# Routed experts: transposing DMAs for the inner rows of the odd tiles 3 to 31

## What was changed

The odd tiles from 3 to 31 join the tiles whose inner rows go through `hs` and a transposing DMA; the even tiles up to 30, and tiles 1, 69 and 70 stay with PE. The counts that PE, ACT and the DMA semaphores wait for are counted accordingly. Nothing else is changed; the SP and DVE code follows `by_dma` as it stands.

```diff
             BY_DMA, DMA_END = 32, NE - 2
-            by_dma = lambda t: BY_DMA <= t < DMA_END
+            by_dma = lambda t: (BY_DMA <= t or t % 2 == 1) and 3 <= t < DMA_END
+            by_pe_upto = lambda t: sum(not by_dma(u) for u in range(t + 1))
+            dmas_upto = lambda t: sum(by_dma(u) for u in range(t % 2, t + 1, 2))
...
                             if not by_dma(t - 2):
                                 pe.wait_ge(s_hl4, BASE_L + t - 1)
                             else:
-                                pe.wait_ge(s_hT[t % 2], 16 * ((t - 2 - BY_DMA) // 2 + 1))
+                                pe.wait_ge(s_hT[t % 2], 16 * dmas_upto(t - 2))
...
                         if 1 <= t <= NE and not by_dma(t - 1):
-                            act.wait_ge(s_ht4, BASE_T4 + (t if t <= BY_DMA else t - DMA_END + BY_DMA))
+                            act.wait_ge(s_ht4, BASE_T4 + by_pe_upto(t - 1))
...
                         if by_dma(t - 1):
                             act.wait_ge(s_he, t)
-                            if t - 3 >= BY_DMA:
-                                act.wait_ge(s_hT[(t - 1) % 2], 16 * ((t - 3 - BY_DMA) // 2 + 1))
+                            if t >= 3 and dmas_upto(t - 3):
+                                act.wait_ge(s_hT[(t - 1) % 2], 16 * dmas_upto(t - 3))
                             nc.scalar.copy(hs[:, (t - 1) % 2, HI, :], he[:, (t - 1) % 2, :]).then_inc(s_hh4, 1)
```

## The computation

```python
x = x + _L0_xattn_ref(_layernorm(x), ctx_1024, ctx_1024)
# _L0_ffn_ref on _layernorm(x):
logits = jnp.einsum('bsd,de->bse', x, Wr) * SCALE
_, idx = jax.lax.top_k(logits + rb, K)                      # K = 2 of E = 8
w = jax.nn.softmax(jnp.take_along_axis(logits, idx, axis=-1), axis=-1)
h = jnp.einsum('bsd,edh->bseh', x, W1) * jax.nn.silu(jnp.einsum('bsd,edh->bseh', x, W3))   # d = 256, h = 512
expert_out = jnp.einsum('bseh,ehd->bsed', h, W2)
...
# _L1_ffn_ref: dense 256 -> 1024, butterfly(up_weights, 10 stages), gelu, butterfly(down_weights), dense 1024 -> 256
```

## The kernel as it stood

| what | value |
|---|---|
| time, median of 3 runs | 1034.27 us (1031.96 to 1034.97) |
| profiled execution, span | 1030.3 us |
| PE busy | 948.0 us (92%) |
| DVE busy | 690.7 us (67%) |
| POOL busy | 568.0 us (55%) |
| ACT busy | 535.1 us (52%) |
| transposing DMAs of `hT`, issue to landing | 3.1 us median, 4.9 us longest |
| mean granted TensorE clock | 0.982 |

### One profiled run, no edit

How to read it: one execution, slowest core, us unless ns; L and a number is a source line. 1 busy time by engine, 2 the same in 40 slices (tenths; PEclk the granted TensorE clock), 3 DMA queues, 4 the chain that set the end, 5 groups by cost and what they waited for, 6 DMA issues and landing times. The chain is left out here.

```text
span 1030.3 us, 26101 instructions
## 1 busy us (share of the span) xinstructions
PE 948.0 (92%) x9026; PEld 742.8 (72%) x9026; DVE 690.7 (67%) x1618; ACT 535.1 (52%) x1076; POOL 568.0 (55%) x715
## 2 busy tenths in 40 slices
PE   4878888778999899999999999949999999999998
PEld 3656666557888566666666666638989988898897
DVE  5879889858777444444565655468999965556554
ACT  4878888633555233333333333345445437677674
POOL 6878888404775379999999952066566301100000
PEclk9999999989999999999999999969999999999999
DMA  4587666276998565654445465434444212111110
GB/s 123 159 196 173 164 168 155 84 285 209 361 334 294 155 210 173 213 182 161 96 114 126 109 134 125 96 102 130 147 144 141 91 35 79 42 60 44 41 52 32
DMA packets 172869, 147.85 MB, mean 143 GB/s; under 512 B 83952, under 2 KB 156880, under 8 KB 170960
## 3 DMA queue, kind: packets, MB, share of 16 engines
q1 hardware_dynamic: 163520, 111.60, 38.6%
q0 software_dynamic: 9232, 34.67, 10.1%
HBM read 80.03 MB, written 48.10 MB: 124 GB/s over the span
## 5 line engine op out<-in xcount | busy, mean ns | idle before, releaser
L1090 PE MATMUL Ge<-wm,xT 128*128 x426 | 104.2, 381 | 1.9 <-DVE xT L1195 1.0
L1090 PE MATMUL Ye<-wm,hT 128*128 x852 | 104.8, 273 | 0.2 <-DVE hT L1187 0.2
L1090 PE MATMUL Ue<-wm,xT 128*128 x426 | 104.4, 382 | 0.0
L1090 PEld LDWEIGHTS Ye<-wm,hT 128*128 128x128 f16 x852 | 83.2, 98 | 24.1 <-issue 0.5
L1951 ACT ACTIVATE gf<-H,bup,wdesc 128x256 f32<-128x256 f32 x128 | 71.8, 564 | 53.7 <-DVE g L1924 33.0
L1980 PE MATMUL H<-T6s,wm 128*128 128x256 f16 x768 | 94.0, 273 | 2.6 <-PEq L1389 1.6
L392 DVE TENSOR_REDUCE nmx<-S 128x8 bf16<-128x1024 f32 x64 | 78.3, 1224 | 25.5 <-PE S L550 22.6
L1992 PE MATMUL Y<-wm,g 128*128 128x256 f16 x768 | 93.8, 273 | 1.1 <-DVE g L1924 1.1
L1422 POOL DMA_INDIRECT yg<-ys_d,slot x64 | 66.0, 1031 | 48.3 <-DMA ys_d<-ye 30.9
L1924 DVE SCALAR_TENSOR_TENSOR g<-gf,g 128x512 f16<-128x512 f32 x64 | 44.3, 692 | 71.3 <-ACT g L1956 71.3
L1158 ACT ACTIVATE sg<-Ge 128x512 f32<-128x512 f32 x71 | 42.4, 597 | 79.5 <-PE Ge L1090 79.5
(11 more groups left out here) (292 smaller groups left out, 2423.9 us busy)
## 6 DMA issues: line engine op xcount, KB each, us to landing
stage<-in_L_ffn_W_dram SPq DMA_DIRECT2D x24, 512.0 KB, 7.2
xs_d<-zeros SPq DMA_DIRECT2D x36, 256.0 KB, 3.8
ys_d<-ye SPq DMA_DIRECT2D x71, 128.0 KB, 2.0
xe<-xs_d SPq DMA_DIRECT2D x69, 128.0 KB, 2.5
bw<-in_L_ffn_up_weights_dram POOLq DMA_DIRECT2D x7, 1024.0 KB, 6.6
bw<-_L_ffn_down_weights_dram POOLq DMA_DIRECT2D x7, 1024.0 KB, 5.2
xb<-in_x_dram SPq DMA_DIRECT2D x16, 256.0 KB, 3.1
cb<-in_ctx_dram SPq DMA_DIRECT2D x16, 256.0 KB, 3.6
```

Of the source, the lines that this page charges most:

```text
L1090: last = nc.tensor.matmul(bank, left[:, xp, c, :], wm[:, kind, bass.ds(e, 1), wp, c * width:(c + 1) * width], start=i == 0 and c == 0, sto ...
```

## Forecast, written ahead of the run

The prediction took PE to bound the routed-expert stage, with POOL's butterfly matrices limiting the fold of tile 34; +4 us there and +2 us for the clock on 1034.3 us gave 1040.3 us, range 1036.0 to 1043.5.

## Timing with the edit

Change in run time: +0.87%.

The changed kernel takes 1042.39 us (median of 4 runs, 1040.21 to 1043.59) against 1033.55 us for the kernel before beside it: a ratio of 1.0087, 95% interval 1.0073 to 1.0101, so 8.8 us slower. Ratios are taken over fast runs alone, and a run over 1.5% above the fastest of its kernel counts as slow. The profiled execution has a span of 1039.8 us, 9.5 us more than before.

What follows compares the result with a forecast made beforehand.

Steps and rivals of the forecast that it cites:

- Saving on PE: Routed-expert stage: each of fifteen odd tiles saves PE 0.43 us, so PE reaches tile 34's bias fold some 6.5 us earlier.
- POOL is delayed by DVE: Butterflies before the fold: DVE's SBUF subtractions cost POOL 0.34 to 0.45 us per tile, 5 to 7 us in all.
- PE stands idle at the fold for up to 10 us: Bias fold of tile 34: PE waits for POOL's butterfly matrices, ready at 512 to 513.5 us, folding 3 to 5 us later.
- The limit forecast there: Bias fold of tile 34: it also waits for POOL's last addition, at 506.6 us before, so at most 2.0 us can be won.
- Clock loss of 2 us: After the fold's idle stretch: PE runs about 4 us of work at half clock, costing some 2 us more.
- the +4 us at the fold: Forecast sum's first term: PE folds tile 34 later because POOL is late, 3 to 5 us, entered as +4.
- Late transposing DMAs cost nothing: Before tile 34's fold: PE's waits for late transposing DMAs fall inside its idle stretch and cost nothing.
- the 6.5 us: Routed-expert stage: how much earlier PE would reach tile 34's fold without fifteen PE-turned tiles, at 502 instead of 508.6 us.
- The way to the other side: Fold of tile 34: DVE alone waits, POOL keeps pace, fold starts at 506.7 us without clock loss; kernel takes 1032.4 us.

## Looking back

### Why the prediction was right about the time and wrong about the place of the loss

**The main cause.** The change makes DVE subtract two SBUF operands in the odd tiles 3 to 31, where it read one from PSUM. POOL runs its four multiplications per rotation one behind the other, and of 13 subtractions that came in the midst of them 12 did not get in before the last had ended: the median is 3.64 us in these tiles against 0.68 us unhindered, everything behind it on DVE is late, and PE waits 11.4 us for `he`. With `he` of just those tiles in PSUM and every transposing DMA kept, the kernel took 1032.9 us instead of 1042.4, level with the kernel before (ratio 0.9994, 0.9976 to 1.0012). With only such a subtraction added to the kernel before in these 15 tiles, and no DMA, it took 1040.2 us (ratio 1.0070, 1.0045 to 1.0095). With a wait after every POOL operation of the butterflies, the subtraction took 2.3 us at most, and PE waited for `he` no more; that kernel took 1046.3 us, as POOL itself became late.

**Saving on PE: right in size, never seen at the end.** The prediction took 0.43 us per tile turned by PE. Until tile 5 the changed kernel goes from 0.74 us behind to 0.14 us ahead, 0.88 us for the two DMA tiles 3 and 5. Then the pairs fall into step with POOL's rotation of 9.78 us and each costs 0.67 us more than before instead of 0.43 us less.

**POOL is delayed by DVE: right in kind, and about in size.** It said 5 to 7 us by 0.34 to 0.45 us for each of 15 to 16 tiles. POOL was ready at 513.2 instead of 506.6 us, 6.6 us later, of which 1.2 us is its later start (367.6 instead of 366.4 us). One addition in 13 of the 14 rotations took 1.60 instead of 1.27 us.

**PE stands idle at the fold for up to 10 us: wrong, the step that failed.** The prediction read a subtraction of 2.02 us in the kernel before as a price for POOL alone and put DVE's own wait at nothing, without a reason; it had seen one such wait, which began in the last multiplication of a rotation and so ended after it. In the midst of the multiplications it lasted until their end in 12 of 13 cases, up to 4.67 us. DVE's slack before the next tile was used up, and PE lost its time tile by tile: 8.2 us behind by tile 30. It came to the fold at 516.8 us, 3.6 us after POOL was ready, and did not idle there at all. The limit forecast there came to light only when the main cause was away: with `he` in PSUM the fold waits 0.67 us for POOL, which ends at 508.2 us.

**Clock loss of 2 us: wrong.** It was to follow from the idle stretch at the fold. PE's gaps up to the fold are at most 1.9 us each, and the granted clock stays at 1.00 in the stretches from 420 to 600 us. So the +4 us at the fold and the +2 us for the clock were two terms for things that did not happen. That their sum, 6 us, lay near the measured 8.8 us, and the time of 1040.3 us only 2.1 us low, was luck. In the trace the loss is 8.2 us until the fold and a further 1.2 us at tile 50, where PE waited 1.05 us for one transposing DMA.

**Late transposing DMAs cost nothing: true for the changed kernel's tiles 3 to 31, for another reason.** They were said to fall into the idle stretch. In fact, with the tiles in step with POOL, a DMA in the middle of the stage went out ahead of the next weight load (issue at 450.2 us, load at 452.8 us), and the median landing was 3.1 us. With `he` in PSUM the order turned there (load at 449.6 us, DMA at 450.2 us), the median landing was 5.2 us and PE's named waits for these DMAs were 2.3 us in all. This is part of why that kernel only drew level and didn't gain the 6.5 us.

**The way to the other side.** It was given as 1032.4 us, for POOL keeping its pace and the fold at 506.7 us. In the changed kernel DVE did most of the waiting, but its waiting was what cost PE the time. The kernel with `he` in PSUM came out near those figures, fold at 508.3 us and 1032.9 us, though there DVE does not wait at all and POOL is ready 1.6 us later than before (508.2 us).

### What to carry to other kernels

Before work is moved from PSUM to SBUF operands on DVE, look at what POOL does in that stretch: an engine that seems half idle can be held up by a run of POOL operations without a wait (here the four multiplications of a rotation). Such a wait shows as a long duration of one instruction and in no list of waits, so compare the min, median and max of the same form. Keep one operand in PSUM, if a bank is free, and only then ask what else stands at the next meeting point; here that was POOL itself, and the landing of the transposing DMAs.

### What the runs showed of the hardware

- DVE's subtraction with two SBUF operands is mostly kept out by a whole run of POOL multiplications, not by one: 3.64 us (median) beside multiplications of some 1.55 us each. Of 25 that began in a multiplication with another behind it and no wait between, 23 were held until the last had ended; the two others, in the last rotation, got in before the next, and so did both that came between two additions. With a wait on a semaphore between them, five of five got in before the next one (1.29 to 2.02 us). The Trainium skill, page "SBUF — State Buffer", section "SBUF: two separate sides", states that DVE with two SBUF inputs and GpSimd take a shared pair of ports as an exclusive lock, held for one whole instruction. That one waits while the other has its operation agrees with these traces; that the hold ends with one instruction does not, in 23 of the 25 cases, and here the measurement decides.
- The same subtraction with one operand in PSUM is untouched beside the same POOL work: 678 to 681 ns in all 15 cases.
- POOL pays too, but less: 0.33 us in the addition behind the multiplications (1.60 against 1.27 us), whether DVE had waited 0.2 or 4.0 us; and 0.45 us where DVE got in between two additions without a wait (1.72 against 1.27 us, in the last rotation).
- The landing time of a transposing DMA went with its place against the 1 MB weight loads: 3.1 us in the changed kernel, 5.2 and 6.7 us (medians) where the spacing was changed, 18.6 us at worst where the first loads were issued 1.9 to 5.9 us apart (one execution of 1052.0 us). What exactly delays it there was not isolated.
